# Tile 15 of a two-layer graph attention by band copies, with its low parts, first queries and last transfers rearranged

## The edit

Tile 15 takes the way of tile 31: band transfers directly within SBUF, of which ScalarE issues one in each of the four chunks. The low parts of entries 45 to 47 go from GpSimd to VectorE. The first queries wait for the high part of x before their first product and for the low part before its use. The last rows are stored with one transfer by SyncE and one by ScalarE.

```diff
 def by_dve(jj):
-    return (GROUPS - 1) * BLOCKS <= jj < ENTRIES and jj % 2 == 1 or jj >= LAYERS * ENTRIES - QUARTER
+    if jj < (GROUPS - 1) * BLOCKS:
+        return jj > (GROUPS - 1) * BLOCKS - QUARTER
+    return jj < ENTRIES and jj % 2 == 1 or jj >= LAYERS * ENTRIES - QUARTER
...
-def by_copies(n):
-    return n != TILES - 1
+def by_scratch(n):
+    return n % TILES != TILES - 1
...
+        def lent(i):
+            return BANDS - 1 if i < BANDS - 1 else BANDS - 2
...
             def spread_last(n):
                 sp.wait_ge(tile_turned, (n - SLOTS + 1) * GROUP)
                 for i in range(CHUNKS):
                     sp.wait_ge(combined, n * CHUNKS + i + 1)
                     for b in range(BANDS):
-                        if b != i:
+                        if b != i and not (n == TILES - 1 and b == lent(i)):
                             sp.dma_start(band(bands, i)[:, n % SLOTS, b], band(mix, b)[:, n % SLOTS, i * BANK:(i + 1) * BANK])\
                                 .then_inc(last_banded, DMA)
...
             for n in range(ALL):
-                if n == ALL - 1:
+                if by_scratch(n):
+                    spread(n)
+                else:
                     spread_last(n)
-                elif by_copies(n):
-                    spread(n)
-                    sp.wait_ge(own_copied, COPIED[n] * BANDS)
-                else:
-                    sp.wait_ge(adj_ordered, n // TILES + 1)
+                    sp.wait_ge(last_banded, DMA * BANDS * (BANDS - 1) * (n // TILES + 1))
+                sp.wait_ge(own_copied, (n + 1) * BANDS)
                 if n + SLOTS < ALL:
                     load_adj(n + SLOTS)
...
-            for i in range(BANDS // 2):
-                sp.dma_start(out_groups[GROUPS - 1, i, :, GROUP - 1], band(rows_of(ALL - 1), i)[:, GROUP - 1])\
-                    .then_inc(stored_of(ALL - 1), DMA)
+            sp.dma_start(out_groups[GROUPS - 1, 0:2, :, GROUP - 1], rows_of(ALL - 1)[0:2 * BAND, GROUP - 1])\
+                .then_inc(stored_of(ALL - 1), DMA)
...
             def copy_own(n, parts=range(BANDS)):
...
+                    if n == TILES - 1:
+                        b = lent(i)
+                        act.dma_start(band(bands, i)[:, n % SLOTS, b], band(mix, b)[:, n % SLOTS, i * BANK:(i + 1) * BANK])\
+                            .then_inc(last_banded, DMA)
...
             quarter(TILES - 1)
-            order_adj(TILES - 1)
             split_x1(0)
             softmax(TILES - 1)
-            quarter(TILES)
+            j0 = BLOCKS * (GROUPS - 1) - QUARTER
+            keep_hi(j0)
+            keep_hi(j0 + 1)
+            copy_own(TILES - 1, (0,))
+            keep_hi(j0 + 2)
+            copy_own(TILES - 1, (1,))
+            keep_hi(j0 + 3)
+            copy_own(TILES - 1, (2, 3))
             split_x1(1)
...
-            for i in range(BANDS // 2, BANDS):
-                act.dma_start(out_groups[GROUPS - 1, i, :, GROUP - 1], band(rows_of(ALL - 1), i)[:, GROUP - 1])\
-                    .then_inc(stored_of(ALL - 1), DMA)
+            act.dma_start(out_groups[GROUPS - 1, 2:4, :, GROUP - 1], rows_of(ALL - 1)[2 * BAND:, GROUP - 1])\
+                .then_inc(stored_of(ALL - 1), DMA)
...
             finish(TILES - 1)
+            for jj in range(BLOCKS * (GROUPS - 1) - QUARTER + 1, BLOCKS * (GROUPS - 1)):
+                keep_lo(jj)
             turn_tile(TILES - 2)
             keep_z(GROUPS - 2)
             turn_tile(TILES - 1)
...
                 if gg == 0:
                     pe.wait_ge(m_hi, 1)
-                    pe.wait_ge(x_lo, CC)
+                    pe.wait_ge(x_hi, CC)
...
+                        if gg == 0 and jc == 0 and b:
+                            pe.wait_ge(x_lo, CC)
...
             for jj in range(j0 - QUARTER, j0):
                 mix_block(jj)
-            turn_last(TILES - 1)
             queries(GROUPS, first_pair)
```

More of the change, by code:

```diff
@@ L54, in by_dve @@
 def by_dve(jj):
-    return (GROUPS - 1) * BLOCKS <= jj < ENTRIES and jj % 2 == 1 or jj >= LAYERS * ENTRIES - QUARTER
+    if jj < (GROUPS - 1) * BLOCKS:
+        return jj > (GROUPS - 1) * BLOCKS - QUARTER
+    return jj < ENTRIES and jj % 2 == 1 or jj >= LAYERS * ENTRIES - QUARTER
 LO_BY_DVE = [sum(by_dve(k) for k in range(jj + 1)) for jj in range(LAYERS * ENTRIES)]
-def by_copies(n):
-    return n != TILES - 1
-COPIED = [sum(by_copies(k) for k in range(n + 1)) for n in range(ALL)]
-COPIED_OF_SLOT = [sum(by_copies(k) for k in range(n % SLOTS, n + 1, SLOTS)) for n in range(ALL)]
+def by_scratch(n):
+    return n % TILES != TILES - 1
+BOUNCED = [sum(by_scratch(k) for k in range(n + 1)) for n in range(ALL)]
+BOUNCED_OF_SLOT = [sum(by_scratch(k) for k in range(n % SLOTS, n + 1, SLOTS)) for n in range(ALL)]
 LO_BY_POOL = [jj + 1 - LO_BY_DVE[jj] for jj in range(LAYERS * ENTRIES)]
@@ L191, in two_layer_attention @@
         x_first_loaded, x_rest_loaded = sem("x_first_loaded"), sem("x_rest_loaded")
-        adj_ordered = sem("adj_ordered")
         adj_loaded = [sem(f"adj_loaded{i}") for i in range(SLOTS)]
@@ L212, in two_layer_attention @@
         exped, inverted, combined = sem("exped"), sem("inverted"), sem("combined")
-        tile_turned, last_turned, mix_hi, mixed = sem("tile_turned"), sem("last_turned"), sem("mix_hi"), sem("mixed")
+        tile_turned, mix_hi, mixed = sem("tile_turned"), sem("mix_hi"), sem("mixed")
         pool_lo, dve_lo, rows_kept = sem("pool_lo"), sem("dve_lo"), sem("rows_kept")
@@ L266, in spread @@
                 for i in range(CHUNKS):
-                    sp.wait_ge(bounced[i], len(others(i)) * DMA * COPIED[n])
+                    sp.wait_ge(bounced[i], len(others(i)) * DMA * BOUNCED[n])
                     for at in others(i):
@@ L324, in _ @@
             sp.wait_ge(last_normed, 1)
-            for i in range(BANDS // 2):
-                sp.dma_start(out_groups[GROUPS - 1, i, :, GROUP - 1], band(rows_of(ALL - 1), i)[:, GROUP - 1])\
-                    .then_inc(stored_of(ALL - 1), DMA)
-            for k in range(GROUP):
-                sp.wait_ge(stored[k], BANDS * DMA * (3 if k == GROUP - 1 else 2))
+            sp.dma_start(out_groups[GROUPS - 1, 0:2, :, GROUP - 1], rows_of(ALL - 1)[0:2 * BAND, GROUP - 1])\
+                .then_inc(stored_of(ALL - 1), DMA)
+            for k in range(GROUP - 1):
+                sp.wait_ge(stored[k], 2 * BANDS * DMA)
+            sp.wait_ge(stored[GROUP - 1], (2 * BANDS + 2) * DMA)
         @block.gpsimd
@@ L490, in softmax @@
                     act.wait_ge(combined, n * CHUNKS)
[L491 to L494, removed]
+                nc.scalar.activation(probs_by_tile, scores, ACT.Exp, bias=exp_bias[:, n % 2:n % 2 + 1], scale=1.0,
                                      accum_out=row_sum[:, n % 2:n % 2 + 1]).then_inc(exped, 1)
@@ L504, in copy_own @@
                                          ACT.Copy).then_inc(own_copied, 1)
+                    if n == TILES - 1:
+                        b = lent(i)
+                        act.dma_start(band(bands, i)[:, n % SLOTS, b], band(mix, b)[:, n % SLOTS, i * BANK:(i + 1) * BANK])\
+                            .then_inc(last_banded, DMA)
             def quarter(t):
-                if t < TILES:
-                    copy_own(t - 1)
+                copy_own(t - 1)
                 for k in range(QUARTER):
@@ L537, in normalize @@
                 nc.scalar.activation(rows, rows, ACT.Identity, bias=shift[:, k:k + 1], scale=inv_std[:, k:k + 1]).then_inc(normed, 1)
[L539 to L545, removed]
             act.dma_start(ident[:], ident_in).then_inc(ident_loaded, DMA)
@@ L769, in combine @@
                 dve.wait_ge(inverted, n + 1)
[L770 to L777, removed]
                 dve.wait_ge(adj_loaded[n % SLOTS], BANDS * DMA * (n // SLOTS + 1))
@@ L785, in turn_tile @@
                 gg, k = n // GROUP, n % GROUP
[L786 to L791, removed]
+                dve.wait_ge(own_copied, (n + 1) * BANDS)
+                if by_scratch(n):
+                    dve.wait_ge(banded[n % SLOTS], DMA * BAND_LOADS * BOUNCED_OF_SLOT[n])
+                else:
+                    dve.wait_ge(last_banded, DMA * BANDS * (BANDS - 1) * (n // TILES + 1))
                 if n == 0:
@@ L806, in turn_tile @@
                         dve.wait_ge(dve_lo, LO_BY_DVE[last_read])
[L807 to L811, removed]
                 for q in range(GROUP):
@@ L1153, in make_rows @@
                     ins.then_inc(mixed, 1)
[L1155 to L1163, removed]
             def tile(t):
```

## The computation

```python
def _layer(x, cooccur, wq, bq, wk, bk, wv, bv, scale):
    q = x @ wq.T + bq
    k = x @ wk.T + bk
    v = x @ wv.T + bv
    att = jax.nn.softmax(jnp.einsum('ac,bc->ab', q, k) * scale, axis=-1)
    att = att + cooccur
    return jax.nn.relu(att @ v)
...
x = _layer(x, cooccur, wq0, bq0, wk0, bk0, wv0, bv0, scale) + (x @ wres.T + bres)
x = _layer(x, cooccur, wq1, bq1, wk1, bk1, wv1, bv1, scale) + x
...
x = _layernorm(x + _L0_gnn_ref(...), axis=-1)
```

## Baseline

| what | value |
|---|---|
| time, median of 3 runs | 443.01 us (441.2 to 444.27) |
| profiled execution, its own time | 441.8 us |
| span of the profile | 440.0 us |
| TensorE matmul busy | 432.4 us, 98% |
| VectorE busy | 346.5 us, 79% |
| ScalarE busy | 275.4 us, 63% |
| GpSimd busy | 188.1 us, 43% |
| granted TensorE clock, mean | 1.00 of full speed |
| chain that ended last | PE 79%, DVE 9%, DMA 3%, ACT 3%, POOL 2% |

### Profiler output for the unedited kernel

The page is one execution under the profiler, slowest core; times in us unless marked ns, Lnnn a source line. Parts: engine busy times, 40 slices in busy tenths (PEclk is TensorE's granted clock), DMA queues, the critical chain, the costliest instruction groups (busy, mean ns, idle before and its releaser), DMA issues.

```text
span 440.0 us, 6705 instructions
## 1 busy us (share of the span) xinstructions
PE 432.4 (98%) x2184; PEld 366.1 (83%) x2184; DVE 346.5 (79%) x626; ACT 275.4 (63%) x449; POOL 188.1 (43%) x199
## 2 busy tenths in 40 slices
PE   8999999999999999999999999999999999999995
PEld 7888887888888888887879888888888888888885
DVE  3767999777677677799954699688588878888894
ACT  4665576667354766693522668567677757777762
POOL 1200003344144444456883004555155535555793
PEclk9999999999999999999999999999999999999999
DMA  8948888889798879888031579888978987898631
GB/s 260 251 122 239 245 234 233 236 227 243 205 231 237 226 211 241 236 230 185 0 97 48 164 218 257 234 240 238 254 182 244 245 238 210 220 240 232 209 89 48
DMA packets 47042, 90.18 MB, mean 205 GB/s; under 512 B 9372, under 2 KB 19488, under 8 KB 42912
## 3 DMA queue, kind: packets, MB, share of 16 engines
q1 hardware_dynamic: 46288, 89.62, 75.6%
q10 hardware_dynamic: 656, 0.14, 0.2%
q0 software_dynamic: 64, 0.00, 0.0%
HBM read 63.25 MB, written 25.69 MB: 202 GB/s over the span
## 4 chain that ended last, share of the span: by engine, by line
PE 79%; DVE 9%; DMA 3%; ACT 3%; POOL 2%; issue 2%; SPq 1%; POOLq 0%; DVEq 0%; ACTq 0%
PE psum L1094 34%; PE psum L1114 15%; PE psum L1148 13%; PE psum L1151 8%; PE psum L1071 4%; PE psum L1061 4%; DVE chunk_max L751 2%; DVE turned L813 2%; DVE mix L781 1%; DMA band_scratch<-mix 1%; POOL ring L349 1%; DVE probs L775 1%; DMA turned<-x_columns 1%; ACT probs L494 1%; POOL x1T L373 1%
## 5 line engine op out<-in xcount | busy, mean ns | idle before, releaser
L349 POOL TENSOR_TENSOR ring<-turned,ring 128x512 fp32r<-128x512 f32 x116 | 153.2, 1352 | 221.2 <-ACT ring L485 221.2
L1094 PE MATMUL psum<-x_hl,q_hl 128*128 128x512 f32 x768 | 181.0, 390 | 0.5 <-ACT probs L494 0.3
L1094 PEld LDWEIGHTS psum<-x_hl,q_hl 128*128 128x128 f32 x768 | 142.6, 188 | 30.3 <-issue 1.7
L494 ACT ACTIVATE probs<-psum,exp_bias 128x2048 f32<-128x2048 f32 x32 | 63.1, 1973 | 87.5 <-DVE exp_bias L761 87.4
L1114 PE MATMUL psum<-ring,v_hl 128*128 128x512 f32 x384 | 90.2, 391 | 0.4 <-POOL ring L349 0.2
L781 DVE SCALAR_TENSOR_TENSOR mix<-probs,inv_sum,mix 128x512 f32<-128x512 f32 x124 | 87.1, 765 | 1.1
L751 DVE TENSOR_REDUCE chunk_max<-psum 128x1 f32<-128x512 f32 x128 | 80.4, 678 | 7.4 <-PE psum L1094 7.1
L1114 PEld LDWEIGHTS psum<-ring,v_hl 128*128 128x128 f32 x384 | 71.6, 188 | 16.7 <-POOL ring L349 1.9
L503 ACT ACTIVATE bands<-mix 32x512 f32<-32x512 f32 x124 | 77.9, 628 | 10.6 <-DVE mix L781 7.8
L485 ACT ACTIVATE ring<-turned 128x512 fp32r<-128x512 f32 x128 | 71.9, 622 | 19.3 <-PE psum L1114 8.5
L813 DVE STREAM_TRANSPOSE turned<-bands 128x512 f32<-128x512 f32 x124 | 77.0, 678 | 2.6 <-ACT bands L503 1.3
(11 more groups left out here) (87 smaller groups left out, 278.4 us busy)
## 6 DMA issues: line engine op xcount, KB each, us to landing
mix<-adj SPq DMA_DIRECT2D x128, 256.0 KB, 5.5
band_scratch<-mix SPq DMA_DIRECT2D x60, 192.0 KB, 4.0
bands<-band_scratch SPq DMA_DIRECT2D x60, 192.0 KB, 2.9
band_scratch<-mix SPq DMA_DIRECT2D x60, 128.0 KB, 3.8
bands<-band_scratch SPq DMA_DIRECT2D x60, 128.0 KB, 2.7
band_scratch<-mix SPq DMA_DIRECT2D x60, 64.0 KB, 3.6
bands<-band_scratch SPq DMA_DIRECT2D x60, 64.0 KB, 2.7
y<-x_columns SPq DMA_DIRECT2D x8, 256.0 KB, 3.3
```

What stands on the lines that cost most here:

```text
L349: pool.tensor_tensor(ring_block(jj, 1), turned_block(jj), ring_block(jj, 0).bitcast(F32), ALU.subtract).then_inc(pool_lo, 1)
L494: nc.scalar.activation(to, of, ACT.Exp, bias=exp_bias[:, n % 2:n % 2 + 1], scale=1.0, accum_out=row_sum[:, n % 2:n % 2 + 1]).then_inc(expe ...
L1094: ins = nc.tensor.matmul(psum[:, c, :], q_hl[:, gg % 2, a, jc, t * P:(t + 1) * P], x_hl[:, b, jc, c * BANK:(c + 1) * BANK], start=(i == 0 ...
```

## Timing with the edit

The kernel now needs 0.84% more time.

The changed kernel takes 445.82 us (median of 7 runs, 444.98 to 446.85); the kernel before, run beside it, 442.14 us (7 runs, 441.2 to 444.27). The ratio is 1.0084, with a 95% interval of 1.0064 to 1.0105: slower by 0.84%, outside the predicted range of 439.2 to 444.0 us. The profiled execution has a span of 443.2 us, against 440.0 us before.

What follows compares the result with a forecast made beforehand. The prediction took TensorE to bound the kernel where the change acts; gains of 0.7 us in the middle, 0.4 us at the start and 0.4 us at the end summed to 1.5 us, giving 441.5 us, range 439.2 to 444.0.

Steps and rivals of the forecast that it cites:

- one transfer per engine instead of two saves half of the issuing, 0.4 us: End of the kernel: one last store per engine instead of two saves about half of 0.78 us of issuing, 0.4 us.
- The strongest way to the other side: Middle: tile 15's band transfers land late, or VectorE's low parts follow all four slow combinations; TensorE waits 4 us more, 445.5 us.
- The middle step: Tile 15: TensorE loses 1.91 us of transposes, but waits 0.9 us and 0.3 us; net gain 0.7 us.
- the wait for VectorE's low part: Middle: VectorE's low parts queue behind four combinations, priced at 0.3 us of waiting.
- VectorE's combinations: Middle: four combinations of 1523 ns each beside GpSimd should shrink, as GpSimd makes only one low part there.
- the waiting behind the queries of layer 1: Middle: after 3.0 us of queries TensorE wants GpSimd's low part near 208.2 us, gets it about 209.0, waits about 0.9 us.
- what the prediction feared of late band transfers: Middle: tile 15's band transfers land late, one of two alternatives for TensorE waiting 4 us more, 445.5 us.
- The first queries, 0.4 us: Start of the kernel: the first queries no longer wait 0.39 us for VectorE's low part, counted as 0.4 us gained.

## Looking back

### Why the prediction was wrong

**The outcome and its main cause.** The kernel became 0.84% slower (445.82 us against 442.14 us, interval 0.64 to 1.05%) because its last stores take 3.0 us longer. The kernel before with nothing but the two merged stores took 1.0077 of its time (1.0053 to 1.0101); the changed kernel with four stores again took 1.0029. Each merged store has two bands as its outermost dimension and, by the DMA engines' busy share of 0.13 and the packet count, ran on two of the 16 DMA engines. With the same two stores of 64 KB, the rows written one behind the other into a buffer in place of the output so that the outermost dimension is 64, the end came 2.69 us after VectorE's last result instead of 5.65 us. With four stores of 32 KB that again cover two bands each, it came after 5.66 us.

The rule stands in the Trainium skill, "DMA: Bandwidth & Descriptors", in the section on why a DMA increments its semaphore by 16 and not by 1: a transfer issued from SyncE or ScalarE uses the largest number of engines up to 16 that divides the slowest dimension of both its access patterns. By that rule the trace agrees: 2 bands gave 64 + 2 packets for 64 rows, 64 rows as the outermost dimension gave 64 + 16, and stores of 32 rows gave 16 more than their rows each. The same section says that such a transfer takes the lowest-numbered engines; by that, SyncE's store and ScalarE's share one pair, and the trace agrees with a mean share of 0.13 (two of 16) while both run.

**The step that failed: one transfer per engine instead of two saves half of the issuing, 0.4 us.** The sum took the issue time as the price of a store and the landing as given. The landing was the price: 3.04 us more, the largest term in the profile and of the other sign. Even the issue did not shrink: SyncE's went from 0.78 us for two stores to 0.66 us for one, ScalarE's from 0.85 us to 1.36 us. The strongest way to the other side was sought in the band transfers and the low parts of the middle, which cost nothing near the 4 us put on them; the stores at the end were not among the rivals.

**The middle step, a gain of 1.91 - 0.9 - 0.3 = 0.7 us.** From the scores of tile 15 to those of tile 16 the changed kernel took 37.79 us instead of 38.03 us: the direction of the forecast, a third of its size. The transposes went, and the wait for VectorE's low part was 0.29 us, as said. VectorE's combinations took 3.78 us for four, 0.95 us each instead of 1.52 us, as said. What was mis-sized is the waiting behind the queries of layer 1: from them to the scores of tile 16 it grew by 1.3 us, not 0.9 us. It stands at two places in the changed kernel, in the rows of TensorE's weight loads (PEld):

```profile
207.80 10.77 PEld L1110 LDWEIGHTS psum<-ring,v_hl 128*128 128x128 f32 x48 [0.55 <-POOL ring L358]
...
219.81 4.41 PEld L1110 LDWEIGHTS psum<-ring,v_hl 128*128 128x128 f32 x20 [1.24 <-POOL ring L358]
```

The first is the wait that the prediction priced at 0.9 us. At the second the kernel before waits too, but only 0.55 us, and the prediction had no term for it. Ahead of it the reload of x stands behind tile 15's transfers in SyncE's program, and is issued from 206.5 us instead of 197.4 us; GpSimd waits 0.89 us for it at 214.4 us, and TensorE 0.82 us for GpSimd's next low part at 219.8 us. In the kernel with the new tile 15 and its low parts alone, GpSimd did not wait for x there (it began at 214.92 us), TensorE waited 0.44 us for VectorE instead, and the whole stretch took 37.44 us.

The direction is not safe either. In the changed kernel with four stores again, the same stretch took 38.74 us, longer than before: the loads that SyncE issues once tile 15's bands have landed began at 206.45 us instead of 204.73 us, its turned squares came late, and TensorE waited for ScalarE's high part of them:

```profile
208.04 4.32 PE L1110 MATMUL psum<-ring,v_hl 128*128 128x512 f32 x16 [0.99 <-ACT ring L493]
```

That is what the prediction feared of late band transfers, at a quarter of the price that it put on it.

**What the middle step left out: 1.3 us at the end of the kernel.** Of the changed kernel's lead of 1.1 us over the kernel before, at the scores of tile 31, nothing is left at the last rows. The lead itself is of a size by which single executions differ; the loss behind it is not. In all five profiles with the new tile 15 it takes 30.3 us from the first score product of tile 31 to VectorE's last addition of rows; in all three without it, 29.0 us. With the new tile 15 and its low parts alone the kernel took 1.0025 of the time before (1.0007 to 1.0043), so that, counted to the end, the middle is a loss and not a gain. The timelines show what happens inside. First the kernel before, GpSimd and VectorE:

```profile
414.62 0.19 POOL L359 TENSOR_TENSOR shift<-mean_var,minus_one 128x1 f32<-128x1 f32 x1
414.95 0.19 POOL L362 TENSOR_TENSOR shift<-shift,inv_std 128x1 f32<-128x1 f32 x1
...
415.23 4.82 DVE L781 SCALAR_TENSOR_TENSOR mix<-probs,inv_sum,mix 128x512 f32<-128x512 f32 x4
```

Then the changed kernel, with GpSimd, VectorE, ScalarE and TensorE:

```profile
413.88 0.19 POOL L368 TENSOR_TENSOR shift<-mean_var,minus_one 128x1 f32<-128x1 f32 x1
414.51 0.52 POOL L371 TENSOR_TENSOR shift<-shift,inv_std 128x1 f32<-128x1 f32 x1 [0.45 <-POOL shift L368]
...
414.23 2.74 DVE L779 SCALAR_TENSOR_TENSOR mix<-probs,inv_sum,mix 128x512 f32<-128x512 f32 x4
...
415.07 0.60 ACT L546 ACTIVATE y<-y,shift,inv_std 128x256 f32<-128x256 f32 x1 [0.94 <-POOL shift L371]
...
418.17 0.74 PE L1147 MATMUL psum<-v_hl,ring 128*128 128x256 f32 x4 [0.56 <-POOL ring L358]
...
429.94 5.06 PE L1147 MATMUL psum<-v_hl,ring 128*128 128x256 f32 x40 [0.25 <-DVE ring L811]
```

Before, GpSimd's last small operation ends just ahead of VectorE's combine. In the changed kernel it comes during the combine, starts 0.45 us late and takes 0.52 us instead of 0.19 us. ScalarE's normalization waits 0.94 us for it, the next high and low parts come behind, and TensorE waits 0.56 us for them, and 0.25 us more for VectorE's low part of the last tile; together these are 0.8 of the 1.3 us. The same idle time of GpSimd (0.43 to 0.45 us) stands in all five profiles with the new tile 15 and in none of the three others. Ahead of it VectorE pauses for 0.26 us before its transposes of tile 28, in those profiles and not in the others:

```profile
400.80 2.49 DVE L805 STREAM_TRANSPOSE turned<-bands 128x512 f32<-128x512 f32 x4 [0.26 <-POOL ring L358]
```

What that pause waits for stays open: the profile names GpSimd's low parts, but those that the program waits for there were made two tiles earlier. A pause of this kind is not new: in the second layer the five profiles have one of 0.17 to 0.19 us at 342 to 344 us as well, and the three others have one of that length at 283 to 284 us, each ahead of transposes. Each pause is followed within 0.6 to 3.5 us by a transfer of the kind "instruction" (8 KB) on queue q14; the trace does not say for which engine. So it could be the loading of VectorE's program, which the change makes longer (629 instructions instead of 626), and then the change only moved the pause to a place where it costs; no run tried that. That the pause, rather than something else of the middle, leads to the collision is argued from the order of events and was not tried by itself either.

**The first queries, 0.4 us.** The wait of 0.39 us is not in the trace of the changed kernel. But it is not in that of the kernel with the new tile 15 and its low parts alone either, whose first queries still wait for the low part of x: there x landed earlier, and ScalarE took it up at 6.96 us instead of 7.94 us. The new order of the first queries alone measured 0.9989 (0.9966 to 1.0012), so that the gain is neither shown nor excluded.

### What to carry to other kernels

Before transfers are merged, look at the outermost dimension that the merged access pattern gets: here two pieces of 32 rows became one pattern of 2 x 32, and 16 DMA engines became 2. In a last store nothing hides that; its landing, not its issue, is what to price, and the packet count of the queue shows how many engines took part. And a lead that TensorE gains in the middle has to be followed to the end of the kernel, through the stages in which other engines set the pace.

### What the runs showed of the hardware beyond that

Two stores on two different queues, SyncE's and ScalarE's, together kept only 0.12 to 0.13 of the 16 DMA engines busy, and moved 36 GB/s. With 64 as their outermost dimension the same two stores reached a share of 0.49 and 119 GB/s over 1.1 us. A store over few engines also held its issuing engine longer: ScalarE 1.36 us with an outermost dimension of 2 against 0.51 us with 64, for the same 64 rows.

In tile 15 of the kernel before, with GpSimd at work beside it, VectorE's combination of 128x512 took 752 ns at the fastest and 1776 ns at the median. Tile 31's four combinations took 4.82 us in the kernel before, where GpSimd's low parts ran beside them for the most part, and 2.74 us in the changed kernel, where these began only toward the end. There a GpSimd operation on 128 numbers, started during the combinations, took 0.52 us instead of 0.19 us; VectorE's four, at 2.74 us, were no longer than tile 14's in the kernel before.
